# Causal attention: the triangle cleared by GpSimd behind the exponential, in place of masks added by TensorE

### Which function is being tuned?

```python
k = jnp.concatenate([k_img, k_word], axis=1)
v = jnp.concatenate([v_img, v_word], axis=1)
q, k, v = _split_heads(q_word), _split_heads(k), _split_heads(v)
scores = jnp.einsum('bhqd,bhkd->bhqk', q, k) / jnp.sqrt(jnp.float32(HDIM))
causal = kj <= qi + 1            # kj = 0 is the image key
scores = jnp.where(causal[None, None], scores, jnp.float32(MASK_OUT))
attn = jax.nn.softmax(scores + mask, axis=-1)
out = jnp.einsum('bhqk,bhkd->bhqd', attn, v)
```

### What does the change do?

For 15 of the 16 pairs the small matmuls that add the mask are left out; the last score matmul of each unit then closes the accumulation and gives the signal. Behind the exponential, GpSimd sets the entries above the diagonal of the probabilities to zero with `affine_select`, five instructions a pair: two blocks in one instruction and one block in another for each head, and the two blocks of the last unit in one. It does so for pair m - 1 behind the shift of pair m, and signals `maskedC`, for which `pv_c` now waits. The last pair keeps the masks of TensorE. A wait behind the zeroing of `vA` early in the kernel goes through another semaphore.

```diff
-            nc.gpsimd.memset(vA, 0.0).then_inc(sem["vA_zeros"], 1)
-            pool.wait_ge(sem["vA_zeros"], 1)
+            step(nc.gpsimd.memset(vA, 0.0))
...
+            def clear_masked(m, i):
+
+                def clear(a, n):
+                    nc.gpsimd.affine_select(a, a, [[0, n], [1, P]], ALU.is_ge, 0.0, base=0, channel_multiplier=-1)\
+                        .then_inc(sem["maskedC"], 1)
+                if i < 2:
+                    pool.wait_ge(sem["expC"], 5 * m + 3 + i)
+                    row = prob_t(2 * m + i)
+                    clear(row.rearrange("p (n c) -> p n c", n=2)[:, :, 0:P], 2)
+                    clear(row[:, 7 * P:8 * P].unsqueeze(1), 1)
+                else:
+                    pool.wait_ge(sem["expC"], 5 * m + 5)
+                    clear(shifted_probs(m, 4)[:, :, 0:P], 2)
...
+                if m:
+                    for i in range(3):
+                        clear_masked(m - 1, i)
...
-                    return M(ps[:, 4 + u % 2, col:col + w], keys[r, kt * P:kt * P + P], q[r, kt * P:512], start=start, stop=False)
-
-                def band(u, j, blocks, last=True):
+                    return M(ps[:, 4 + u % 2, col:col + w], keys[r, kt * P:kt * P + P], q[r, kt * P:512], start=start,
+                             stop=(m < PAIRS - 1 and not (start and kt)))
+
+                def band(ins, j, blocks, last=True):
+
+                    if m < PAIRS - 1:
+                        return ins
...
-                pe.wait_ge(sem["expC"], 10 * g + 10)
+                pe.wait_ge(sem["maskedC"], 5 * min(2 * g + 2, PAIRS - 1))
+                if g == PAIRS // 2 - 1:
+                    pe.wait_ge(sem["expC"], 5 * PAIRS)
```

More of the change, by code:

```diff
@@ L1946, in shifted_pair @@
                     pe.wait_ge(sem["halfC"], m + 1)
-                    part(u0, 1, 2, 2 * P, False)
-                    band(u0, 1, four_tiles(4 + u0 % 2)[:, 2:3, :]).then_inc(sem["stC"], 1)
+                    ins = part(u0, 1, 2, 2 * P, False)
+                    band(ins, 1, four_tiles(4 + u0 % 2)[:, 2:3, :]).then_inc(sem["stC"], 1)
                     return
@@ L1953, in shifted_pair @@
                 if units[0] == 0:
+                    inss = [part(u0 + i, i, 0, 0, True) for i in units]
                     for i in units:
-                        part(u0 + i, i, 0, 0, True)
-                    for i in units:
-                        band(u0 + i, i, four_tiles(4 + (u0 + i) % 2)[:, 0:1, :]).then_inc(sem["stC"], 1)
+                        band(inss[i], i, four_tiles(4 + (u0 + i) % 2)[:, 0:1, :]).then_inc(sem["stC"], 1)
                 elif units[0] == 4:
-                    part(u0, 0, 2, 0, True)
-                    band(u0, 0, four_tiles(4 + u0 % 2)[:, 0:1, :], last=False).then_inc(sem["halfC"], 1)
+                    ins = part(u0, 0, 2, 0, True)
+                    band(ins, 0, four_tiles(4 + u0 % 2)[:, 0:1, :], last=False).then_inc(sem["halfC"], 1)
                 else:
@@ L1963, in shifted_pair @@
                     part(u0, j, 1, 0, True)
-                    part(u0, j, 3, 3 * P, False)
-                    band(u0, j, four_tiles(4 + u0 % 2)[:, 0::3, :]).then_inc(sem["stC"], 1)
+                    ins = part(u0, j, 3, 3 * P, False)
+                    band(ins, j, four_tiles(4 + u0 % 2)[:, 0::3, :]).then_inc(sem["stC"], 1)
             def pv_c(g):
```

### What did one profiled run look like?

The page is one execution under the profiler, slowest core; times in us unless marked ns, Lnnn a source line. Parts: engine busy times, 40 slices in busy tenths (PEclk is TensorE's granted clock), DMA queues, the critical chain, the costliest instruction groups (busy, mean ns, idle before and its releaser), DMA issues.

```text
span 717.2 us, 13437 instructions
## 1 busy us (share of the span) xinstructions
PE 586.4 (82%) x4976; PEld 346.9 (48%) x4976; DVE 507.4 (71%) x946; ACT 471.1 (66%) x1150; POOL 237.0 (33%) x270
## 2 busy tenths in 40 slices
PE   7479997587698998898887978877789879777985
PEld 3222224145445665565564545433567653456763
DVE  6785243965689898987687668179973659986563
ACT  5449997765286887786245546567677649668752
POOL 6022005301188897785232000000354200045400
PEclk9769998889855555558599989899899999989998
DMA  8600000000000000000000000000000000000001
GB/s 302 196 1 1 1 1 2 0 0 1 0 1 2 1 1 1 1 3 1 1 1 2 1 2 1 2 0 0 2 2 3 1 1 0 1 2 2 3 1 30
DMA packets 9348, 10.28 MB, mean 14 GB/s; under 512 B 2906, under 2 KB 8004, under 8 KB 9156
## 3 DMA queue, kind: packets, MB, share of 16 engines
q1 hardware_dynamic: 9284, 9.43, 4.0%
HBM read 8.91 MB, written 0.52 MB: 13 GB/s over the span
## 4 chain that ended last, share of the span: by engine, by line
PE 42%; DVE 37%; ACT 10%; issue 6%; POOL 3%; DMA 1%; DVEq 0%; ACTq 0%; POOLq 0%
PE ps L1804 4%; PE ps L1637 4%; ACT arena L682 3%; PE ps L1791 3%; DVE s_nmB L1261 3%; PE ps L1982 3%; PE ps L1708 3%; DVE s_dss L1427 2%; PE ps L1680 2%; POOL arena L492 2%; DVE s_nmD L1537 2%; PE ps L1934 2%; PE ps L2261 2%; PE ps L2251 2%; DVE arena L1455 2%
## 5 line engine op out<-in xcount | busy, mean ns | idle before, releaser
L492 POOL TENSOR_SCALAR arena<-arena,s_rB,s_zpu 128x512 uint8<-128x512 f32 x128 | 113.4, 924 | 34.4 <-DVE s_rB L1195 34.2
L720 ACT ACTIVATE arena<-ps,s_nmB 128x512 f32<-128x512 f32 x128 | 86.6, 683 | 30.8 <-DVE s_nmB L1261 30.1
L1261 DVE TENSOR_REDUCE s_nmB<-ps 128x2 f32<-128x1024 f32 x64 | 77.3, 1218 | 8.9 <-PE ps L1791 8.7
L1643 PE MATMUL ps<-ones 128*128 128x512 f16 x164 | 48.9, 452 | 20.5 <-ACT s_rn L673 3.6
L682 ACT ACTIVATE arena<-ps 128x1024 f32<-128x1024 f32 x64 | 60.9, 1026 | 6.2 <-PE ps L1692 6.2
L1331 DVE TENSOR_REDUCE s_nmx<-ps 128x2 f32<-128x1024 f32 (+1 forms) x64 | 49.7, 819 | 14.1 <-PE ps L1913 13.7
L1804 PE MATMUL ps<-cst,arena 128*128 128x128 f32 x256 | 58.1, 403 | 0.5 <-ACT arena L712 0.5
L1791 PE MATMUL ps<-staged 8*128 8x512 f16 x128 | 45.6, 568 | 10.3 <-ACT arena L720 9.3
L1804 PEld LDWEIGHTS ps<-cst,arena 128*128 128x128 f32 x256 | 46.8, 211 | 13.7 <-POOL arena L492 7.0
L547 POOL COPY arena<-arena 64x512 f32<-64x512 f32 x16 | 11.6, 723 | 100.8 <-PE ps L2127 98.6
L1537 DVE TENSOR_REDUCE s_nmD<-ps 128x4 f32<-128x512 f32 x32 | 22.1, 689 | 30.6 <-PE ps L2165 28.1
(11 more groups left out here) (370 smaller groups left out, 1534.3 us busy)
## 6 DMA issues: line engine op xcount, KB each, us to landing
w_d<-in_wqkv SPq DMA_DIRECT2D x2, 768.0 KB
vec<-in_vec SPq DMA_DIRECT2D x1, 1200.0 KB, 10.4
vec<-in_vec SPq DMA_DIRECT2D x1, 960.0 KB, 8.4
w_h<-in_w SPq DMA_DIRECT2D x2, 341.0 KB
x_tok<-in_x SPq DMA_DIRECT2D x1, 512.0 KB, 4.0
arena<-in_w_f SPq DMA_DIRECT2D x2, 256.0 KB, 7.9
rope<-in_rope SPq DMA_DIRECT2D x1, 512.0 KB, 9.0
w_do<-in_wo SPq DMA_DIRECT2D x2, 256.0 KB
```

Source lines behind the costliest of these rows:

```text
L492: nc.gpsimd.tensor_scalar(u8[:, n % 4, j // 2, :, 2 * (j % 2)], prob[:, n % 2, j * 512:j * 512 + 512], sm("rB", 8)[:, c:c + 1], sm("zpu", ...
L720: nc.scalar.activation(prob[:, n % 2, j * 512:j * 512 + 512], ps[:, j, :], ACT.Exp, bias=sm("nmB", 8)[:, c:c + 1], accum_out=sm("sumB", 8) ...
L1261: free(V.tensor_reduce(sm("nmB", 8)[:, c:c + 2], ps[:, 2 * half:2 * half + 2, :], X, ALU.max, negate=True), "maxB")
L1643: M(ps[:, 5, :], ones16[:, :], ones16[:, 0:1].to_broadcast([P, 512]), start=True, stop=True)
```

### How fast was the old version?

| what | value |
| --- | --- |
| time, median of 3 runs | 720.65 us (718.44 to 725.46) |
| the profiled execution | 719.11 us, span 717.2 us |
| TensorE matmuls, busy | 586.4 us (82%) |
| VectorE, busy | 507.4 us (71%) |
| ScalarE, busy | 471.1 us (66%) |
| GpSimd, busy | 237.0 us (33%) |
| chain that ended last | TensorE 42%, VectorE 37%, ScalarE 10%, GpSimd 3% |

### What happened to the run time?

The kernel now needs 0.87% less time.

The changed kernel takes 717.59 us (median of 10 runs, 713.83 to 718.71); the kernel before 724.65 us (median of 10 runs, 718.44 to 726.23). The ratio is 0.9913, with a 95% interval of 0.9885 to 0.9942; that is 6.3 us of the time before (the two medians lie 7.1 us apart). The profiled execution of the kernel before (719.11 us) was one of its shortest, so against that trace the changed kernel's (716.8 us) is ahead by only 2.3 us.

A forecast was written before the change was run, and what follows sets the result against it. TensorE was taken to set the order of the attention between 380 and 460 us; 12 pairs at 0.5 us gave a 6 us gain, with GpSimd's selections off the path, so 714.5 us, range 708 to 721.5.

The forecast's parts named there:

- 12 pairs at 0.5 us: Causal attention, 380 to 460 us: removed masks gain 0.5 us in each of 12 pairs, 6 us in all.
- Near 415 us, where VectorE leads: Stretch of the causal attention where VectorE, not TensorE, was taken to lead, as before 382 us.
- two masks hold back the next scores by 0.27 us: TensorE, 395.90 to 396.17 us: two mask matmuls, priced by starts, delay the next scores by 0.27 us.
- about 1 us a pair: TensorE in the causal attention: twelve masks are worth about 1 us a pair if all lay on the path.
- part of the removed time would turn into waits: Next scores also wait for the previous exponential, row maxima on VectorE and the shift through VectorE and GpSimd; no size.
- 2 to 3 us a pair: GpSimd: five selections, 1,024 elements in all, take about 2 to 3 us of each 6.1 us.
- about 2 us to spare: Before the product that needs cleared probabilities, some 2 us remain for clearing; nothing of it should reach the path.
- The strongest way to the other side: Selections cost about 1.3 us whatever their width; GpSimd needs 7 us a pair against 6.1: +12 us, about 732 us.
- a lesser way to lose time: TensorE, less busy, is granted a lower clock more often; no size given.

### Why was the prediction right, and where its terms were off?

**The main cause.** The change makes the kernel faster (0.9913 of the time before, 0.9885 to 0.9942, or 6.3 us) because TensorE led the causal attention and no longer spends its time on the masks. With the masks put back beside the selections the kernel took 0.9971 of the time before (0.9950 to 0.9992), so the masks are worth about 4.2 us. The other 2.1 us were gained with the masks still there, and why stays open: the semaphore exchanged alone gave 1.0014 (0.9992 to 1.0035). At full clock two pairs of heads take 11.31 us in place of 12.13, so a pair gains 0.41 us. The same size came out in the other direction: with the masks added twice, two pairs took 12.97 us.

**The sum.** The prediction was 714.5 us, 6.15 us under the median of 720.65 us that three runs had given. With ten runs that median is 724.65 us, so the measured 717.59 us is 3.1 us above the forecast, while the gain of 6.3 us is close to it. The gain was formed as 12 pairs at 0.5 us, and that sum doesn't come out of the traces in this form. A pair gains 0.41 us where the clock is full, and not 0.5. Near 415 us, where VectorE leads and the prediction counted nothing, two pairs gain too: from the fourth product to the fifth the traces without masks take 15.4 us, those with them 15.9 to 16.0. And from the start of the first product to that of the seventh, which is twelve pairs, three traces with masks (the kernel before, the semaphore exchanged, masks and selections) take 79.7, 81.7 and 78.3 us, and three without (the changed kernel, the selections left out, matmuls added to fill TensorE) 76.3, 78.1 and 75.5: 3.3 us less on average, with falls of the clock in all of them. Where the rest of the 6.3 us was gained the traces don't show. Ahead of the first product they don't separate the kernels: from the start of the last quantisation to it, 38.0, 40.2 and 40.4 us with masks, 37.8, 39.3 and 36.8 without.

**The price of a mask.** The prediction read that two masks hold back the next scores by 0.27 us, and took about 1 us a pair from it for twelve (six times 0.27 would be 1.6). This step failed. Without masks the next scores come no sooner: 0.49 us after the ones before them (393.54 to 394.03), against 0.48 with masks (395.69 to 396.17). In both kernels they start about 0.15 us after the end of the exponential that frees their bank, so these two masks lay in a wait for ScalarE. What was gained lies elsewhere. In one iteration, from the scores for the row maxima at 393.52 us (391.60 in the changed kernel) to the product with the values, 3.13 us became 2.73: 0.18 us are the last two masks ahead of the product, 0.08 us four masks behind the first transposed scores, and 0.14 us a shorter wait for the copy of the shifted queries.

The prediction did say that part of the removed time would turn into waits, and named the exponentials and the shift of the row maxima. That was right. The waits of the changed kernel from 375 to 460 us (us in total, times, longest):

```profile
PEld ps L1949 <- issue: 11.3, 29, 0.8
...
PEld ps L1938 <- POOL arena L540: 2.1, 6, 0.7
```

The first row is TensorE's idle time ahead of the transposed scores for which the profile names no cause; it was 7.3 us with masks, and the 0.36 us ahead of the scores at 394.03 are part of it. TensorE's weight loads for turning the shifted queries now wait 2.1 us for the shift on GpSimd, where before the change they waited 0.4 us, once. The selections are not what delays the shift: with them left out this wait was 2.5 us.

**The selections beside the path.** The prediction gave them 2 to 3 us a pair, with about 2 us to spare before the product that reads them. They take 2.0 us a pair (30.5 us for 15), the selections ahead of the product at 405.7 us end at 404.2, so 1.5 us were to spare there, and no wait of the product for GpSimd is in the trace. With the selections left out the kernel was no faster (0.9939, 0.9913 to 0.9965). With masks and selections together the period stayed at 12.13 us. The strongest way to the other side, 1.3 us a selection, was three times too high: 256 columns take about 440 ns.

**The clock.** A lower granted clock was named as a lesser way to lose time, without a price. It was there. In the changed kernel the seventh product with the values ran at half clock (0.50 in the stretch, 1.2 of 2.4 GHz) and took 4.42 us in place of 2.29, after stretches of 2 us in which TensorE was busy for 1.3 to 1.6 us. With three matmuls that nothing reads in each of two late iterations the clock stayed full there, the product took 2.29 us, and the kernel took 714.83 us; its interval (0.9850 to 0.9916) overlaps the changed kernel's, so by the times alone the filling isn't shown to help. Of the clock, the Trainium skill, "TensorE: Matmul & The Clock Gate", section "What's actually happening", says that the throttled state is the default and that activity releases it. The trace with the filling agrees: 1.00 in every stretch from 438 to 446 us.

Still the clock isn't simply a cost of the change. In the trace with the selections left out, where TensorE has no masks either, the seventh product took 4.42 us as well; in the first trace of the kernel before and with masks and selections together it took 2.29. In a second trace of the work before (only a semaphore exchanged, 723.69 us), the seventh product ran at a lower clock too, and took 3.87 us. Between that trace and the changed kernel's the account is: up to the seventh product the changed kernel is 7.6 us ahead (452.67 against 445.10); the seventh and eighth products give back 2.7 us (3.87 + 2.36 against 4.42 + 4.50); and the first layer of local attention, in which nothing was changed, gives 1.9 us, as everything behind the causal attention takes 255.0 us there and 253.1 us here. Two stretches of that layer, from 40 us after the end of the eighth product, first with the masks:

```profile
506.90:516.90 10.00, 8.27 (x94) 5.65 (x94) 9.04 (x15) 6.37 (x22) 2.47 (x2) 0.83 0.01 2
516.90:526.90 10.00, 9.44 (x98) 7.23 (x100) 8.22 (x12) 5.71 (x21) 5.91 (x6) 0.52 0.01 2
```

and in the changed kernel:

```profile
502.00:512.00 10.00, 8.93 (x94) 5.70 (x94) 8.96 (x15) 5.64 (x20) 3.04 (x3) 0.73 0.01 2
512.00:522.00 10.00, 8.26 (x121) 6.39 (x121) 8.86 (x15) 6.10 (x22) 6.29 (x6) 0.83 0.01 2
```

The granted clock is the number after the five engines: 0.52 in the second stretch with the masks, 0.83 without. Against the first trace of the kernel before, the changed kernel is 4.1 us ahead up to the seventh product (449.24 against 445.10), gives 2.1 us back in the seventh and eighth, and gains nothing behind them (253.1 us in both). So the closeness of 6.15 and 6.3 us is partly luck: the price of a mask was misread, the pairs left out gain, 2.1 us of the gain aren't the masks', and changes of the clock of 2 to 3 us went both ways. Why the clock of the later layer differs was not settled: the first trace of the kernel before has the shorter fall, too.

### What carries over to other kernels?

Where TensorE leads a stage, masking by extra matmuls is paid on the path, though not by all of them: before pricing one, look at what the next step waits for when the matmul is gone. Here two masks between two groups of scores were worth nothing (0.48 and 0.49 us), as an exponential set that distance, and two ahead of the product 0.18 us. An idle engine behind the next step can do the masking beside the path as long as its queue has room and the reader comes late enough; work out both from the rows of that engine. Compare one full period at full clock in both traces rather than the spans of two executions, and then count how many periods gained it. Where a change makes TensorE idle more, look at the granted clock behind it: here six matmuls of 0.27 us each went with a product of 2.29 us in place of 4.42, in one trace of each kernel.

### What did the runs show of the hardware?

The same instructions take times that differ by more than most terms of the sum: the kernel before ran from 718.44 to 726.23 us, and two traces of its work (one with only a semaphore exchanged) differ by 4.7 us of span (717.2 and 721.9), with the granted clock at 0.841 and 0.830. A longer period need not show in full in the time of the kernel: masks added twice lengthened two pairs by 0.84 us, which over 15 pairs would be 6.3 us, and the kernel took only 1.0028 (1.0000 to 1.0056), about 2 us more. The trace doesn't show why.
